# Scores from both row halves, x loaded first, and the hidden layer's last multiplication on GpSimd, in a fused decoder layer

## What was changed

Loads: x is queued first, then the first w_down block; the first two weight items come later. Scores: DVE also copies the even batch entries to partitions 64 to 127 of `xsw`, so each half of the partitions holds all of x. Quarters 0 and 1 of a chunk's positions are multiplied from partitions 0 to 63, quarters 2 and 3 from 64 to 127; on the upper half the parity is reversed, and views with `::-1` put the order right. Feed-forward: `dequant_hidden` (the multiplication back by the group scale, 128x1376 fp8 to bf16) goes from DVE to GpSimd, which already has `shift_hidden`. Around these, the written order of the instructions on every engine is laid out anew.

```diff
-        x_even_odd = big[0:C, 0:2 * T * L].rearrange("p (n l) -> p n l", n=B)
-        x_by_batch = big[0:C, 0:2 * T * L].rearrange("p (s t l) -> p t s l", s=2, t=T)
+        both_x = big[:, 0:2 * T * L].rearrange("p (n l) -> p n l", n=B)
+        x_pairs = big[:, 0:2 * T * L].rearrange("p (s t l) -> p t s l", s=2, t=T)
+        x_by_batch = (x_pairs[0:C], x_pairs[C:P, :, ::-1])
...
-            load_aw(0)
-            for k in range(2):
-                load_item(k)
             for piece in range(4):
                 load_x(piece)
+            load_aw(0)
...
             for a in range(1, DN):
                 load_aw(a)
+            for k in range(2):
+                load_item(k)
...
+            def dequant_hidden(u):          # GpSimd; the same function is removed from DVE
+                pool.wait_ge(s.h_clipped, u + 1)
+                if u >= 2:
+                    pool.wait_ge(s.tr_ready, tr_no[u - 2, "h1"] + 1)
+                else:
+                    pool.wait_ge(s.tr_ready, tr_no[T - 1, "p13"] + 1)
+                pool.tensor_tensor(groups(hq[:, u % 2]), groups(h8), spread(hk[u % 2][2], GH), ALU.mult
+                                  ).then_inc(s.hq_ready, 1)
...
+            def swap_down(piece):           # DVE
+                dve.wait_ge(s.x_loaded[piece], 16)
+                dve.tensor_copy(xsw[C:P, 4 * piece:4 * piece + 4], xt[0:C, 4 * piece:4 * piece + 4]
+                                ).then_inc(s.swapped_down, 1)
...
+                p = pT[:, c % 3].rearrange("p l (s t) -> p l s t", s=2)
                 for j in range(4):
-                    last = act.activation(pd[:, c % 2, :, j], pT[:, c % 3], ACT.Identity, scale=quarter[:, j:j + 1], bias=zero[:])
+                    last = act.activation(pd[:, c % 2, :, j].rearrange("p l (s t) -> p l s t", s=2),
+                                          p if j < 2 else p[:, :, ::-1], ACT.Identity, scale=quarter[:, j:j + 1], bias=zero[:])
...
                 if c == 0:
                     pe.wait_ge(s.swapped_up, 4)
+                    pe.wait_ge(s.swapped_down, 4)
...
                         at = LG * j + CL * c + l
-                        last = pe.matmul(bank[c % 2][B * j:B * j + B, B * l:B * l + B], x_even_odd[:, :, at],
-                                         x_by_batch[:, :, :, at], start=True, stop=True)
+                        rows = slice(C * (j // 2), C * (j // 2) + C)
+                        last = pe.matmul(bank[c % 2][B * j:B * j + B, B * l:B * l + B], both_x[rows, :, at],
+                                         x_by_batch[j // 2][:, :, :, at], start=True, stop=True)
```

More of the change, by code:

```diff
@@ L361, in decoder_kernel @@
             tr_no[t, group] = len(tr_no)
-        for f in range(5, T - 4):
+        for f in range(5, T - 3):
             for behind, group in slot_groups:
@@ L367, in decoder_kernel @@
             tr_no[t, group] = len(tr_no)
-        for u in range(8, 9):
+        for u in range(9, T - 6):
             for behind, group in turn_groups:
@@ L840, in _ @@
             add_y(T - 1)
+            dequant_hidden(1)
             x2_rsqrt(T - 1)
             shift_hidden(2)
+            dequant_hidden(2)
             shift_hidden(3)
+            dequant_hidden(3)
+            shift_hidden(4)
+            out_rsqrt(0)
             shift_x(T - 1)
-            out_rsqrt(0)
-            shift_hidden(4)
+            dequant_hidden(4)
+            shift_hidden(5)
             out_rsqrt(1)
-            shift_hidden(5)
+            dequant_hidden(5)
+            shift_hidden(6)
+            dequant_hidden(6)
+            shift_hidden(7)
             out_rsqrt(2)
-            shift_hidden(6)
             out_rsqrt(3)
-            shift_hidden(7)
-            out_rsqrt(4)
-            for u in range(12, T - 1):
-                out_rsqrt(u - 7)
-                shift_hidden(u - 4)
+            dequant_hidden(7)
+            for u in range(8, T - 5):
+                shift_hidden(u)
+                out_rsqrt(u - 4)
+                dequant_hidden(u)
             shift_hidden(T - 5)
+            out_rsqrt(7)
             out_rsqrt(8)
+            dequant_hidden(T - 5)
             shift_hidden(T - 4)
+            out_rsqrt(9)
+            dequant_hidden(T - 4)
             shift_hidden(T - 3)
-            out_rsqrt(9)
             shift_hidden(T - 2)
+            dequant_hidden(T - 3)
             out_rsqrt(T - 6)
+            dequant_hidden(T - 2)
+            shift_hidden(T - 1)
             out_rsqrt(T - 5)
-            shift_hidden(T - 1)
             out_rsqrt(T - 4)
+            dequant_hidden(T - 1)
             out_rsqrt(T - 3)
@@ L1083, in _ @@
+            scale_aw(0)
+            shift_scores(1)
+            sum_scores(0)
+            sum_scores(1)
+            shift_scores(2)
+            transpose_probs(0)
+            clip_aw(0)
+            shift_scores(3)
             sum_scores(2)
-            transpose_probs(0)
-            shift_scores(3)
             transpose_probs(1)
+            sum_scores(3)
             transpose_probs(2)
-            sum_scores(3)
             shift_scores(4)
             transpose_probs(3)
+            shift_scores(5)
@@ L1117, in _ @@
-            add_msg(3, 0)
             k_max(0, 2, 0)
             k_max(0, 2, 1)
+            transpose_probs(6)
+            transpose_probs(7)
+            scale_aw(3)
             add_msg(3, 1)
-            clip_aw(3)
-            transpose_probs(7)
-            add_msg(4, 0)
-            k_max(0, 3, 0)
-            k_max(0, 3, 1)
-            add_msg(4, 1)
-            add_msg(5, 0)
+            k_max(0, 3, 0)
+            add_msg(4, 0)
+            add_msg(4, 1)
+            scale_aw(4)
+            add_msg(5, 0)
@@ L1136, in _ @@
             x1_stats(0)
[L1137 to L1140 removed]
+            k_max(1, 1, 0)
+            k_max(1, 1, 1)
+            clip_aw(4)
+            dequant_item(0)
             q_max(0, 0)
             q_shift(0, 0)
[L1143 to L1144 removed]
+            scale_item(2)
             q_max(0, 1)
+            k_max(1, 2, 0)
             q_shift(0, 1)
@@ L1188, in _ @@
             k_max(2, 3, 0)
+            k_max(2, 3, 1)
+            clamp_ss(0)
+            dequant_item(1)
             scale_item(3)
@@ L1475, in _ @@
+            q_shift(T - 1, 0)
+            k_max(T - 1, 0, 0)
+            q_sum(T - 2, 3)
+            k_max(T - 1, 0, 1)
+            scale_x(T - 5)
+            dequant_item(T - 3)
+            clip_item(T - 2)
             k_max(T - 1, 1, 0)
             k_max(T - 1, 1, 1)
-            q_sum(T - 2, 3)
+            x2_stats(T - 4)
             q_max(T - 1, 1)
+            q_shift(T - 1, 1)
             quantize_x(T - 5)
-            q_shift(T - 1, 1)
+            clamp_ss(T - 3)
+            dequant_item(T - 2)
@@ L1573, in _ @@
-            multiply_h(8, 1)
             multiply_h(8, 2)
-            out_stats(4)
+            clip_hidden(7)
             scale_hidden(8)
             multiply_h(9, 0)
+            add_down(4)
             add_down(5)
+            out_stats(4)
             out_stats(5)
-            for u in range(10, T - 5):
-                clip_hidden(u - 3)
-                dequant_hidden(u - 3)
-                multiply_h(u - 1, 1)
-                multiply_h(u - 1, 2)
-                scale_hidden(u - 1)
-                multiply_h(u, 0)
-                add_down(u - 4)
-                out_stats(u - 4)
+            multiply_h(9, 1)
@@ L1624, in _ @@
             clip_hidden(T - 3)
-            dequant_hidden(T - 3)
             add_down(T - 6)
+            out_stats(T - 6)
             multiply_h(T - 1, 0)
-            out_stats(T - 6)
             add_down(T - 5)
-            out_stats(T - 5)
             multiply_h(T - 1, 1)
+            clip_hidden(T - 2)
             multiply_h(T - 1, 2)
             scale_hidden(T - 1)
-            clip_hidden(T - 2)
-            dequant_hidden(T - 2)
-            add_down(T - 4)
-            out_stats(T - 4)
-            add_down(T - 3)
-            out_stats(T - 3)
-            clip_hidden(T - 1)
-            dequant_hidden(T - 1)
-            add_down(T - 2)
-            out_stats(T - 2)
-            add_down(T - 1)
-            out_stats(T - 1)
+            out_stats(T - 5)
+            for u in range(16, T + 4):
+                if u in tiles:
+                    multiply_h(u, 0)
+                add_down(u - 4)
+                out_stats(u - 4)
+                if u in tiles:
+                    multiply_h(u, 1)
+                    multiply_h(u, 2)
+                if u - 1 in tiles:
+                    clip_hidden(u - 1)
+                if u in tiles:
+                    scale_hidden(u)
         @block.scalar
@@ L1850, in _ @@
+            copy_down(1, 1)
             exp_k(1, 0, 0)
             exp_k(1, 0, 1)
+            copy_ctx(0)
+            copy_k(0, 0, 0)
+            norm_x1(0)
+            copy_k(0, 0, 1)
+            exp_k(1, 1, 0)
+            copy_down(2, 0)
+            exp_k(1, 1, 1)
+            copy_down(2, 1)
+            copy_k(0, 1, 0)
```

(280 more changed lines are left out.)

1073 lines of the change are left out of this document (439 added, 634 removed), and 21 rows, old and new, of the table first_groups.

## The program it belongs to

```python
# x, ctx: (32, 64, 512) f32
q = transpose(x, (2, 0, 1))                        # self-attention over the batch, per position l
scores = einsum('lnc,lmc->lnm', q, q) / 8
msg = einsum('lnm,lmc->lnc', softmax(scores), q)
x = layernorm(x + (x + transpose(msg, (1, 2, 0))))
x = layernorm(x + xattn(x, ctx, ctx, Wq, Wk, Wv, Wo, bo, g))   # 8 heads, linear attention, softmax of q and k

def mx_linear(x, w):                               # both sides quantized in groups of 32
    return einsum('bsh,oh->bso', mx_qdq(x), mx_qdq(w))
g, u = mx_linear(x, w_gate), mx_linear(x, w_up)    # FFN = 1376
x = layernorm(x + mx_linear(silu(g) * u, w_down))
# mx_qdq: per group of 32, scale = 2**(floor(log2(max|x|)) - 7); round x/scale to 8-bit float, clip, times scale
```

## Where the time went without the edit

| | us |
|---|---|
| median of 3 runs | 754.82 (753.92 to 754.94) |
| profiled execution | 753.69, span of the trace 751.9 |
| PE busy | 692.3 (92%) |
| DVE busy | 625.4 (83%) |
| GpSimd (POOL) busy | 527.0 (70%) |
| ScalarE (ACT) busy | 481.9 (64%) |
| granted TensorE clock, mean | 0.996 |

### Profiler output for the unedited kernel

The page is one execution under the profiler, slowest core; times in us unless marked ns, Lnnn a source line. Parts: engine busy times, 40 slices in busy tenths (PEclk is TensorE's granted clock), DMA queues, the critical chain, the costliest instruction groups (busy, mean ns, idle before and its releaser), DMA issues.

```text
span 751.9 us, 14539 instructions
## 1 busy us (share of the span) xinstructions
PE 692.3 (92%) x5520; PEld 392.5 (52%) x5520; DVE 625.4 (83%) x893; ACT 481.9 (64%) x869; POOL 527.0 (70%) x631
## 2 busy tenths in 40 slices
PE   0787799988999999999999999999999999999994
PEld 0787788834445445445445445445445454444552
DVE  1396996599888889899889889889888578999995
ACT  3139257477767767778778778777787644445544
POOL 3195474287868867888878878877777764747885
PEclk9999999999999999999999999999999999999999
DMA  9990012100000000001000000000000000001102
GB/s 310 162 226 2 2 30 71 30 15 0 2 29 2 28 2 30 28 1 31 28 2 30 25 5 29 2 29 25 25 2 1 1 1 1 15 29 43 43 15 85
DMA packets 21766, 26.95 MB, mean 36 GB/s; under 512 B 4033, under 2 KB 12225, under 8 KB 21697
## 3 DMA queue, kind: packets, MB, share of 16 engines
q1 hardware_dynamic: 21696, 26.02, 12.4%
HBM read 21.82 MB, written 4.19 MB: 35 GB/s over the span
## 4 chain that ended last, share of the span: by engine, by line
PE 64%; DVE 17%; POOL 6%; issue 5%; ACT 4%; DMA 2%; SPq 0%; POOLq 0%; DVEq 0%; ACTq 0%
PE banks L2518 8%; PE banks L2475 7%; PE banks L2555 7%; PE banks L2508 7%; PE banks L2532 7%; PE banks L2485 7%; PE banks L2460 5%; PE banks L2597 3%; PE banks L2443 3%; DVE big L876 2%; DMA big<-in_x_dram 2%; PE banks L2570 2%; DVE big L926 2%; ACT big L1703 2%; DVE big L881 2%
## 5 line engine op out<-in xcount | busy, mean ns | idle before, releaser
L1650 ACT ACTIVATE big<-banks 128x512 f32<-128x512 f32 (+3 forms) x352 | 199.5, 592 | 113.7 <-PE banks L2508 56.0
L527 POOL TENSOR_TENSOR big<-big 128x512 f32<-128x512 f32 x128 | 132.3, 1045 | 12.7 <-DVE big L976 12.7
L519 POOL TENSOR_TENSOR big<-big 128x512 f32<-128x512 f32 x64 | 87.2, 1368 | 20.1 <-ACT big L1720 19.9
L1715 ACT ACTIVATE big<-banks,big 128x512 f32<-128x512 f32 x128 | 87.3, 686 | 13.2 <-DVE big L956 11.4
L956 DVE TENSOR_REDUCE big<-banks 128x1 f32<-128x512 f32 x128 | 82.4, 676 | 14.5 <-PE banks L2475 14.1
L962 DVE TENSOR_REDUCE big<-banks 128x16 f32<-128x1024 f32 x64 | 77.3, 1208 | 17.2 <-PE banks L2485 16.8
L2518 PEld LDWEIGHTS banks<-ident,big 128*128 128x128 f32 x512 | 54.8, 141 | 69.2 <-ACT big L1650 41.4
L2508 PEld LDWEIGHTS banks<-ident,big 128*128 128x128 f32 x512 | 55.1, 141 | 64.4 <-issue 34.6
L2443 PE MATMUL banks<-big 64*32 64x32 f32 x1024 | 57.5, 441 | 28.2 <-ACT big L1650 20.8
L2508 PE MATMUL banks<-ident,big 128*128 128x128 f32 x512 | 81.2, 283 | 0.7 <-ACT big L1650 0.4
L967 DVE TENSOR_TENSOR big<-banks,big 128x1024 f32<-128x1024 f32 x64 | 77.9, 1217 | 2.5 <-PE banks L2518 1.1
(11 more groups left out here) (107 smaller groups left out, 1286.9 us busy)
## 6 DMA issues: line engine op xcount, KB each, us to landing
big<-in_x_dram SPq DMA_DIRECT2D x8, 1024.0 KB, 13.5
big<-in_ctx_dram SPq DMA_DIRECT2D x16, 256.0 KB, 2.9
out_dram<-big SPq DMA_DIRECT2D x16, 256.0 KB, 2.0
big<-in_L_ffn_w_down_dram SPq DMA_DIRECT2D x4, 688.0 KB, 10.6
big<-in_L_ffn_w_gate_dram SPq DMA_DIRECT2D x10, 256.0 KB, 2.6
big<-in_L_ffn_w_up_dram SPq DMA_DIRECT2D x10, 256.0 KB, 2.9
wg_area<-in_L_xattn_Wq_dram SPq DMA_DIRECT2D x2, 128.0 KB, 11.3
wg_area<-in_L_xattn_Wk_dram SPq DMA_DIRECT2D x2, 128.0 KB, 7.0
```

The source lines that it names most:

```text
L519: pool.tensor_tensor(qfold[:, i % 2], e[:, :, :, 0:DH // 2], e[:, :, :, DH // 2:DH], ALU.add).then_inc(s.q_folded, 1)
L527: pool.tensor_tensor(e, e, r, ALU.mult).then_inc(s.p_ready, 1)
L1650: return act.activation(dst, src, ACT.Copy)
L1715: act.activation(EK[:, f % 2, par, i], bank[par], ACT.Exp, bias=kneg[:, par, i:i + 1], accum_out=ksum[:, f % 2, par, i:i + 1]).then_inc(s. ...
```

## A guess before measuring

It took the start as bound by the load of x, with PE busy 54.6 of 68.8 us in the scores and DVE 97.3 of 100 in the feed-forward; 4 + 14 + 3 = 21 us off 754.8 gave 734, range 717 to 750.

## Timing with the edit

Change in run time: -3.1%.

The kernel after takes 730.37 us (728.91 to 732.63, four runs) against 754.37 us: a ratio of 0.969, 95% interval 0.9656 to 0.9724, so 24 us less. Forecast were 734 us and a range of 717 to 750.

What follows compares the result with a forecast made beforehand.

Steps and rivals of the forecast that it cites:

- Score matmuls on different row halves overlap: Self-attention scores: neighbouring passes on different partition halves may overlap; full overlap would halve 57 us, a quarter is likelier: 14 us.
- x loaded first saves 4 us: Start: about 1.2 MB of weights queued before x cost an estimated 4 us, which loading x first gives back.
- The feed-forward gains 3 us: Feed-forward tail: DVE's relief of 26 us turns mostly into GpSimd's load, leaving 3 us gained.
- The forecast's 109: Feed-forward: GpSimd's 74.4 us per 100 plus 35 us for fourteen multiplication-back passes, unless its small operations shorten.
- the long middle keeps its work: Between scores and feed-forward tail: work unchanged, so no gain or loss was counted there.
- The strongest way to the other side: Scores and feed-forward: halves do not overlap, GpSimd limits, costing 9 us against 4 saved: 760 us; chance of slower 0.08.

## Review

### Why the prediction was right in sum, and wrong in three of its terms

The main cause of the 24 us is the score matmuls on both row halves. In the kernel before all 512 of them read partitions 0 to 63 and took 57.5 us of PE; with half of them on partitions 64 to 127 the same work took 31.4 us. With only this taken back, the kernel after took 755.0 us, against 753.7 for the kernel before in the same series. With only this put into the kernel before, it took 728.4 us, 25.3 us less than that: all of the gain, and no less than the whole change has.

**Score matmuls on different row halves overlap: right in direction, mis-sized.** The forecast gave this 14 us, a quarter of the matmuls' time, because neighbours in the written order come in pairs of the same half and read SBUF with long strides. Measured, a pass (each matmul is two of them) went from 56 to 31 ns, nearly half, and the stretch from the first score to the first message from 75.8 to 49.2 us: 26.6 us. So neither the pairs nor the strides kept the matmuls from coming near half their time. The Trainium skill's page "TensorEngine Tiling (Array Packing)", section "Theoretical Speedup", gives up to 2x where a small dimension is 64 or less; here that is the contraction. The trace agrees, with 1.8 in the matmuls' time (57.5 over 31.4) and 1.5 in the stage.

**Why the stage gained 1.5 and not 1.8.** Inside the scores PE stood still four times for 14.9 us in all (3.7 us before), in the middle of a chunk (64 of these matmuls), with no semaphore to wait for, while the DMA engines were full with loads (the fourth time, 1.8 us, just as these ended). With the loads of the second copy of x, and all loads queued behind them, held back until the scores were done, those pauses were gone. They therefore come from the load traffic. What it delays is PE's own instructions: in each of the four pauses one packet of kind "instruction" landed (at 31.3, 39.6, 48.2 and 53.7 us), and PE went on 1.4 to 1.8 us behind it. The sizes fit. The page lists 44 packets and 0.72 MB in that queue, about 16 KB a packet; 0.92 MB of both such queues over 14,547 instructions is 63 bytes each, so by this estimate a packet holds about 256 instructions, and 256 is what PE issues (128 weight loads, 128 matmul passes) between two pauses. 44 such packets hold 11,264 instructions, and PE has 11,040. Each of these packets took only 1.1 to 1.5 us to move; what kept it from starting sooner isn't seen. Without the pauses the scores ended only 5.5 us earlier, as PE then waited for the softmax on DVE. A stage that is halved meets its next limit soon.

**x loaded first saves 4 us: right at its place, and worth more at the end.** The scores started 4.1 us earlier, as the sizes of the loads ahead of x had said. With the old order of the first loads put back into the kernel after, the time rose by 7.7 us (5.2 by the profiled spans). Of the part beyond 4, the score stage shows 1.8 us (51.0 against 49.2 us); why it got longer, and what made up the rest, is not explained.

**The feed-forward gains 3 us: it gained nothing.** The forecast weighed DVE's relief against GpSimd's new load and named no wait of PE that would go. From the first gate/up matmul to the end it takes 157.3 us, before 156.8. The forecast's reading was right that DVE's relief turns into GpSimd's load: DVE fell from 97 to 85 us in 100, GpSimd rose from 74 to 92. The forecast's 109 was too high by its own rows: the fourteen passes that it counted in the 100 us come to 20.3 us on DVE, which is 12.5 whole ones, so 12.5 times 2.51 us would have given 106. That it was only 92 is in good part because GpSimd's small operations shortened (908 to 694 ns for the one that forms the reciprocal root). GpSimd's scaling of the hidden tiles gained 7 us on the kernel before by tile 9 (its lead, the time by which it is earlier than before, was 21.2 us at tile 0 and 28.2 at tile 9), but PE's gate and up matmuls did not follow: their lead was 21.6 us at the first tile and 22.8 at the last. In the tail it went down to 21.1: the last tile's way now holds a GpSimd pass of 2.51 us where DVE took 1.59, behind GpSimd's roots of earlier tiles, and the last down projection ran at a low granted clock (0.50 from 719.8 to 723.2 us), 3.73 us for 11 matmuls against 2.61. With the multiplication put back on DVE in the new order the kernel took 6.8 us longer, and the feed-forward 162.7 us. That number prices the move in an order laid out for it; the kernel before, with an order laid out for DVE, is as fast in this stage (156.8 us) as the kernel after.

**What the forecast did not have: the new order of the cross-attention gives time back.** With the row halves alone in the old order, the lead stayed between 22.6 and 24.4 us from the first tile of the cross-attention to the last. The forecast said that the long middle keeps its work. It does, at 28.3 us per tile both before and after, but on the way in and out of this steady part the lead fell from 35.6 to 28.6 us and from 28.6 to 21.6 us. The first loss is one wait chain at 257 to 272 us, where DVE stands 6.8 us because a cast is written ahead of other work and waits for GpSimd's scaling of x, and PE stands 5.1 us behind it. Behind it the granted clock was 0.50 until 276.1 us. That chain was read from the trace and not tried. The second is a ctx load written behind a weight item that waits for its buffer: PE stood 5.9 us. With the two loads exchanged the kernel took 721.5 us, 8.9 us less. More than the wait came back, and what fits is the granted clock: it was 0.50 from 528.6 to 535.5 us in the kernel with the wait, where four k-logit passes took 2.08 us instead of about 1.1, and 1.00 in the kernel without it. From PE's start at 529.75 that is 5.75 us at half pace, which costs 2.9 us as an estimate; 5.9 and 2.9 make 8.8.

**Why the sum still came out.** Forecast were 21 us, of which 4 for the start, 14 for the scores and 3 for the feed-forward. Up to the first q logits 33.4 us were won (4.1 at the start, 26.6 in the scores, 2.6 in the messages, rounded), the cross-attention gave back 11.8 net, the feed-forward 0.5; 21.1 us are left in the spans and 24.0 in the medians. The score term was too small by 12.6 us, and the missing term for the new order nearly as large with the other sign. The close sum is luck as far as these two errors cancel.

**The strongest way to the other side** asked for row halves that do not overlap, and for a GpSimd that becomes the limit, and came to 760 us. The first half of it is what the kernel with all scores on partitions 0 to 63 shows: 755.0 us, no gain in spite of all other parts. The second did not come: GpSimd stayed at 92 of 100. Its price was also too small for what it assumed, as 9 us were counted for 100 us of a stage that lasts 157.

### What to carry to other kernels

Many small matmuls with a contraction of 64 are worth spreading over both row halves, even where a second copy of the operand has to be made for it: here four copies of 1.22 us on DVE, beside ScalarE's longer ones of 1.91 us behind each piece of the load, bought 26 us of PE. Judge parts of a change that also rewrites the order by adding a part alone to the old kernel as well as by removing it from the new one: removal priced the order of the first loads at 7.7 and the feed-forward move at 6.8 us, yet everything but the row halves together gained nothing. After a stage got faster, follow the lead at a few milestones to the end and look at each place where it falls; a load queued behind another that waits for a buffer was worth 8.9 us here.

### What the runs showed of the hardware

- PE's instructions come in packets of 16 KB that the profile counts on the same 16 DMA engines as the data (44 of them, 0.72 MB), and PE paused with no wait of its own where these were full. In the pauses of 5.1, 4.2 and 3.8 us the DMA share of the kernel after stood at 1.0 to 1.2; each pause, the fourth of 1.8 us too, ended 1.4 to 1.8 us after such a packet had landed. With the data loads held back there was no pause. In the kernel before, with 56 ns a pass, the pauses came to 3.7 us instead of 14.9.
- The pace of these score matmuls did not follow the granted clock. With the loads held back, a chunk of 128 passes took 3.95 us at a granted clock of 1.0 and 3.89 us at 0.50 (2.4 and 1.2 GHz), while larger matmuls at the low clock took nearly twice as long (2.08 against about 1.1 us, in the kernel after).
- The granted clock fell behind pauses of PE, but also without one. In the kernel after it was 0.50 from 30.3 to 37.1 us, which begins in the pause of 28.0 to 33.1, again from 40.5 to 67.8, though PE was busy without a gap from 55.2 us on, and from 528.6 to 535.5, which begins in the stall of 523.9 to 529.7. With the loads held back it fell at 31.0 us too, where PE had stood still for 0.2 us at most since its start. With all scores on partitions 0 to 63 it stayed at 1.00 throughout them. What sets it in this stage was not settled.
- While score matmuls run, instructions of other engines stretch until the chunk is over. The same exponential on ScalarE (128x512) takes 0.63 us alone and up to 7.49 us in the kernel before, whose chunks last 7 us, and up to 4.12 us in the kernel after, whose chunks last 3.9:

```profile
L1708 ACT ACTIVATE big<-big x8: 617/630/7492, 32.8 to 106.2; 128x512 f32<-128x512 f32 x8
```

```profile
L1719 ACT ACTIVATE big<-big x8: 629/630/4124, 24.2 to 74.5; 128x512 f32<-128x512 f32 x8
```

(Durations are in ns: shortest, median, longest.) The Trainium skill's page "SBUF — State Buffer", section "SBUF: two separate sides", says that PE and ScalarE never wait on anyone there. These rows show a ScalarE instruction with both operands in SBUF that took up to twelve times as long beside the score matmuls, whose f32 operands are read at steps of 2 KB; for this pattern the measurement decides. Whether SBUF or something else is what they share was not tried.
